# First attention pass with its tiles streamed past 64 feature and 32 ones columns

### What does this kernel compute?

```python
def _batchnorm(x, gamma, beta):
    m = jnp.mean(x, axis=0)
    v = jnp.var(x, axis=0)
    return (x - m) * jax.lax.rsqrt(v + EPS) * gamma + beta
def _mlp_block(x, Wm, bm, g, b):
    h = jax.nn.elu(x @ Wm.T + bm) + x
    return _batchnorm(h, g, b)
...
Xw = jnp.einsum('hnd,hde->hne', Xh, W)          # 4 heads of 64
f1 = jnp.einsum('hnd,hd->hn', Xw, V[:, 0, :, 0])
f2 = jnp.einsum('hnd,hd->hn', Xw, V[:, 1, :, 0])
sig = jax.nn.sigmoid(f1[:, :, None] + f2[:, None, :])
att = _masked_softmax(local_pattern[None] * sig, lmask)
Xa = jnp.einsum('hij,hjd->hid', att, Xw)
Xc = Xa.transpose(1, 0, 2).reshape(n, F)
Xn = _batchnorm(Xc, enc_bn_gamma, enc_bn_beta)
emb = _mlp_block(Xn, enc_mlp_W, enc_mlp_b, enc_mlp_bn_gamma, enc_mlp_bn_beta)
Yh = emb.reshape(n, H, D).transpose(1, 0, 2)
Y = jnp.einsum('hij,hjd->hid', att, Yh)
Y = jnp.einsum('hnd,hed->hne', Y, W)
Yc = jax.nn.elu(Y.transpose(1, 0, 2).reshape(n, F))
out = _mlp_block(Yc, dec_mlp_W, dec_mlp_b, dec_mlp_bn_gamma, dec_mlp_bn_beta)
```

### What does the change do?

Streamed tiles, three buffer pairs, folded batch norms, early decode.

In the first pass a step now takes a pair of heads. `attend` loads 64 features as weights and streams the tile past them, then streams it again past 32 columns of ones, at four places of the array, for the sums. Three pairs of tile buffers rotate instead of two. xT is loaded half by half and most of its products move into the first ten steps; the degree products move into steps 20 to 27. The transposes to feature-major go. The scale of the first batch norm of the encode goes into the encode weights, its shift into a bias; those of the second into the head weights and a bias of the decode. The decode of the first pair of heads starts before the end of the second pass.

```diff
+        x_t = [f1[:, 3, :], w_flat[:, 0:N]]
+        xc = f1[:, 1::2, :]
+        tiles = [[att[:, 0, :], att[:, 1, :]], [att[:, 2, :], att[:, 3, :]], [early[:, 0, :], early[:, 1, :]]]
...
+            sp.dma_start(x_t[0], xT[0:P, :]).then_inc(in_x[0], 16)
+            sp.wait_ge(in_x[0], 16)
+            sp.dma_start(adj_row[:, 0, :], adjT[0:P, :]).then_inc(adj_in[0], 16)
+            sp.dma_start(x_t[1], xT[P:2 * P, :]).then_inc(in_x[1], 16)
+            for t in range(STEPS):
+                if t + 2 < NB:
+                    sp.wait_ge(adj_cast, t + 1)
+                    sp.dma_start(adj_row[:, t % 2, :], adjT[(t + 2) * P:(t + 3) * P, :]).then_inc(adj_in[t % 2], 16)
+                sp.wait_ge(mask_done, 4 * t + 4)
+                sp.dma_start(odd_heads[t:t + 1].rearrange("o p n -> p (o n)"), tiles[t % SLOTS][1])\
+                    .then_inc(spilled[t % SLOTS], 16)
...
-            moving(0)
-            moving(1)
...
+                if t >= SLOTS:
+                    act.wait_ge(att_done, t - SLOTS + 1)
+                    if h2:
+                        act.wait_ge(spilled[t % SLOTS], 16 * (t // SLOTS))
+                h = 2 * pair + h2
+                act.activation(tiles[t % SLOTS][h2], f1[:, h, :], ACT.Tanh, scale=0.5,
+                               bias=f2_half[:, j, h:h + 1]).then_inc(tanh_done, 1)
...
+            for t in range(STEPS):
+                for h2 in range(2):
+                    tanh(t, h2)
+                for h2 in range(2):
+                    exp(t, h2)
...
+            for k in range(7):
+                encode_parts(k)
+            keep_emb((0, 1))
+            encode_parts(7)
+            keep_emb((2, 3, 4, 5))
+            even_tanh(2)
+            even_exp(2)
+            keep_emb((6, 7))
...
+            def encode_join():
+
+                for k in range(8):
...
+                    v.scalar_tensor_tensor(e, e, 1.0, enc_r[:, k % 2, :], ALU.min, ALU.add).then_inc(enc_sum, 1)
...
+                    v.scalar_tensor_tensor(cols, cols, bn_a[:, c:c + 1], e, ALU.mult, ALU.add).then_inc(elu_done, 1)
+                    if k:
+                        v.wait_ge(elu_done, k)
+                        bn_measure(xc, k - 1)
...
+            for t in range(STEPS):
+                if t < NB:
+                    cast(t)
+                mask(t, 0)
+                if t == NB:
+                    take_raw()
+                mask(t, 1)
+                if 1 <= t <= 10:
+                    keep_fill(2 * t + 2)
+                    keep_fill(2 * t + 3)
...
+            mask_even(0)
+            invert_sums(1)
             v.wait_ge(in_w, 48)
-            for k in range(8):
-                v.wait_ge(kept["xcT"], k + 1)
-                last = bn_measure(feat_1, k, heads_first=True)
-            batchnorm(feat_1, G_ENC, B_ENC, last)
-            mask_even(0)
-            v.wait_ge(spilled[1], 16 * NB)
-            last = elu_join("enc", feat_2, feat_1, measure=True)
-            batchnorm(feat_2, G_ENC2, B_ENC2, last)
...
+            for i in range(NC):
+                normalise(1, i)
+                if i:
+                    v.wait_ge(xc_ready, NC + i)
+                    bn_measure(xc, NC + i - 1, heads_first=True)
+            v.wait_ge(xc_ready, 2 * NC)
+            power = bn_variance(bn_measure(xc, 2 * NC - 1, heads_first=True))
+            step(bn_affine(power, G_ENC, B_ENC, bn_a, bn_b))
+            for c in range(FB):
+                v.tensor_scalar(w_enc[:, c, :], w_all[:, W_ENC, c, :], bn_a[:, c:c + 1], None, ALU.mult).then_inc(enc_scaled, 1)
...
+            mask_even(1)
+            power = bn_variance(encode_join())
+            mask_even(2)
...
+            elu_join("yw", yT, None, heads_first=True, chunks=range(NC), early_tmp=True)
             take_pair(1)
-            self_loops(ALU.add)
-            elu_join("yw", feat_2, None, heads_first=True)
-            last = elu_join("dec", feat_1, feat_2, measure=True)
-            batchnorm(feat_1, G_DEC, B_DEC, last)
+            elu_join("yw", yT, None, heads_first=True, chunks=range(NC, 2 * NC))
+            last = elu_join("dec", feat_1, yT, measure=True)
+            batchnorm(feat_1, G_DEC, B_DEC, last, meanwhile=lambda: self_loops(ALU.add))
...
-                        mm = pe.matmul(ps[:, HEAD_BANKS * (k % 2) + b // PER_BANK, o:o + MOVING],
-                                       att_tile(k)[:, :, b * P:(b + 1) * P], mov_s[:, k, :],
-                                       start=False, stop=True, skip_group_check=True)
-                    mm.then_inc(att_free, 1)
...
+                for g in range(2):
+                    pe.wait_ge(mask_done, 4 * t + 3 + g)
+                    for n in (2 * g, 2 * g + 1):
+                        for h2 in range(2):
+                            h = 2 * pair + h2
+                            pe.matmul(ps[h2 * D:(h2 + 1) * D, n, :], yh[:, j, h * D:(h + 1) * D],
+                                      tiles[t % SLOTS][h2][:, n * CH:(n + 1) * CH], start=j == 0, stop=j == NB - 1,
+                                      skip_group_check=True)
+                    for q in range(4):
+                        n, h2 = 2 * g + q // 2, q % 2
+                        mm = pe.matmul(ps[32 * q:32 * q + 32, 4 + 2 * pair + g, :], ones_f[:],
+                                       tiles[t % SLOTS][h2][:, n * CH:(n + 1) * CH], start=j == 0, stop=j == NB - 1,
+                                       skip_group_check=True)
+                mm.then_inc(att_done, 1)
...
-            heads_to_features()
-            for k in range(NC):
-                rinv_to_rows(0, k, kept["xcT"], k + 1)
...
+            feature_product("enc", w_enc, xc, first=enc_ready)
+            for i in range(NC - 1):
+                pe.wait_ge(elu_done, FB * (i + 1))
+                for k in (2 * i, 2 * i + 1):
+                    pe.wait_ge(kept["enc"], k + 1)
+                    to_nodes(k)
+            combine(0)
```

More of the change, by code:

```diff
@@ L175, in gnn_stack @@
         mask_done = sem("mask_done")
[L176 to L179, removed]
+        spilled = [sem(f"spilled{s}") for s in range(SLOTS)]
         odd_in = [sem(f"odd_in{s}") for s in range(4)]
@@ L236, in chunk_bank @@
             return FB * ((i + 2) % NC)
[L238 to L243, removed]
         STEPS = 2 * NB
+        FILLS = 24
+        PASS = 2 * STEPS
+        MASKS = 4 * STEPS
+        EMB_MEASURED = 2 * NG + 2
+        SPILLS = [len(range(k, STEPS, SLOTS)) for k in range(SLOTS)]
         block = ctx.enter_context(nc.Block())
@@ L263, in _ @@
[L263 to L274, removed]
@@ L371, in attention @@
[L371 to L407, removed]
@@ new lines, in tanh @@
+            def tanh(t, h2):
+                pair, j = divmod(t, NB)
+                if t == 0 and h2 == 0:
+                    act.wait_ge(kept["f1"], NC)
+                elif t == 0:
+                    act.wait_ge(f1_kept, NC)
+                elif j == 0:
+                    act.wait_ge(fill_kept, 16 + NC * (h2 + 1))
+                if j % 2 == 0 and h2 == 0:
+                    act.wait_ge(f2_kept, 8 * pair + j // 2 + 1)
+                if t >= SLOTS:
[5 more added lines that the diff above has]
+                               bias=f2_half[:, j, h:h + 1]).then_inc(tanh_done, 1)
@@ L409, in even_tanh, with exp @@
+            def exp(t, h2):
+                act.wait_ge(tanh_done, 2 * t + h2 + 1)
+                tile = tiles[t % SLOTS][h2]
+                act.activation(tile, tile, ACT.Exp, scale=0.5).then_inc(exp_done, 1)
             def even_tanh(u):
                 pair, j = divmod(u, NB)
-                if u >= 4:
+                if u < 2:
+                    act.wait_ge(att_done, STEPS - 2)
+                    act.wait_ge(spilled[2], 16 * SPILLS[2])
+                elif u == 2:
+                    act.wait_ge(elu_done, 8)
+                elif u == 3:
+                    act.wait_ge(full["emb"], 8)
+                    act.wait_ge(var_ready, EMB_MEASURED)
+                else:
@@ L420, in even_exp, with elu_parts @@
                 act.activation(even_tile(u), even_tile(u), ACT.Exp, scale=0.5).then_inc(exp_done, 1)
[L422 to L429, removed]
             elu_n = 0
-            def elu_parts(st, bias):
+            def elu_parts(st, biases, chunks=range(8), early_tmp=False):
                 nonlocal elu_n
-                for k in range(8):
-                    b = par[:, bias, k % FB:k % FB + 1] if bias is not None else 0.0
+                for k in chunks:
+                    b = biases(k)
                     act.wait_ge(full[st], k + 1)
@@ L595, in mask_tile, with cast, mask @@
+            def cast(t):
+                v.wait_ge(adj_in[t % 2], 16 * (t // 2 + 1))
+                v.tensor_copy(adj_t[:, t, :], adj_row[:, t % 2, :]).then_inc(adj_cast, 1)
+                v.wait_ge(adj_cast, t + 1)
+            def mask(t, h2):
+                v.wait_ge(exp_done, 2 * t + h2 + 1)
+                tile = tiles[t % SLOTS][h2]
```

(174 more changed lines are left out.)

470 lines of the change are left out of this document (198 added, 272 removed).

### What did one profiled run look like?

How to read it: one execution, slowest core, us unless ns; L and a number is a source line. 1 busy time by engine, 2 the same in 40 slices (tenths; PEclk the granted TensorE clock), 3 DMA queues, 4 the chain that set the end, 5 groups by cost and what they waited for, 6 DMA issues and landing times.

```text
span 902.4 us, 12778 instructions
## 1 busy us (share of the span) xinstructions
PE 872.2 (97%) x4984; PEld 680.6 (75%) x4990; DVE 597.1 (66%) x942; ACT 521.9 (58%) x415; POOL 72.6 (8%) x105
## 2 busy tenths in 40 slices
PE   8999999999999999999999999989999999989995
PEld 5799999999995733322357886778888888878884
DVE  2887778666669856676795445486878688765233
ACT  4889999999996679998539432010111101135530
POOL 1011122111100031000011000000000000000000
PEclk9999999999999999999999999999999999999998
DMA  5477775433332178876100000000000000000001
GB/s 209 164 283 288 285 285 209 165 139 139 139 145 89 74 253 287 305 288 233 52 1 0 1 1 1 0 1 1 1 1 0 1 1 1 1 0 1 24 24 46
DMA packets 17798, 93.35 MB, mean 103 GB/s; under 512 B 1888, under 2 KB 7008, under 8 KB 7136
## 3 DMA queue, kind: packets, MB, share of 16 engines
q1 hardware_dynamic: 16784, 90.58, 26.8%
q10 hardware_dynamic: 976, 2.24, 0.7%
HBM read 57.16 MB, written 35.65 MB: 103 GB/s over the span
## 4 chain that ended last, share of the span: by engine, by line
issue 47%; PE 37%; ACT 10%; DVE 4%; DMA 1%; POOL 0%; SPq 0%; POOLq 0%; DVEq 0%
PE ps L1055 25%; PE ps L1089 3%; ACT big L414 3%; ACT x_now L420 2%; ACT x_now L414 2%; ACT big L420 2%; PE ps L952 2%; PE ps L1008 2%; PE ps L1034 2%; DMA x_now<-in_xT 1%; DVE big L686 1%; PE ps L1017 1%; PE ps L973 1%; PE ps L984 1%; DVE bn_st L653 0%
## 5 line engine op out<-in xcount | busy, mean ns | idle before, releaser
L1055 PEld LDWEIGHTS ps<-mov_s,big 128*128 128x128 f32 x2048 | 231.0, 192 | 5.6 <-DVE big L596 3.1
L1055 PE MATMUL ps<-mov_s,big 128*128 128x96 f32 x2048 | 234.0, 276 | 0.2 <-DVE big L596 0.2
L596 DVE TENSOR_TENSOR big<-big,adj_t 128x1024 f32<-128x1024 f32 x128 | 149.5, 1227 | 58.8 <-ACT big L393 58.0
L545 ACT ACTIVATE f_all<-f_all 128x1024 f32<-128x1024 f32 x32 | 33.8, 1057 | 207.6 <-DVE f_all L892 205.8
L388 ACT ACTIVATE big<-f_all,f_half 128x2048 f32<-128x2048 f32 x64 | 124.8, 1993 | 7.2 <-PE ps L1055 6.6
L393 ACT ACTIVATE big<-big 128x2048 f32<-128x2048 f32 x64 | 118.4, 1899 | 0.0
L1290 PE MATMUL ps<-node_a,f_all 128*128 128x257 f32 x512 | 115.5, 383 | 2.5 <-ACT f_all L545 2.5
L1263 PE MATMUL ps<-big 128*128 128x256 f32 x512 | 111.8, 379 | 0.0
L1290 PEld LDWEIGHTS ps<-node_a,f_all 128*128 128x128 f32 x512 | 97.5, 192 | 17.1 <-issue 2.7
L1263 PEld LDWEIGHTS ps<-big 128*128 128x128 f32 x512 | 96.7, 190 | 12.9
L504 ACT ACTIVATE wide<-adj_t 128x1024 fp32r<-128x1024 bf16 x64 | 65.7, 1074 | 44.2 <-PE ps L1189 35.2
(11 more groups left out here) (162 smaller groups left out, 1024.3 us busy)
## 6 DMA issues: line engine op xcount, KB each, us to landing
odd_heads<-big SPq DMA_DIRECT2D x32, 1024.0 KB, 3.9
node_a<-in_adjT SPq DMA_DIRECT2D x16, 1024.0 KB, 6.0
f_all<-odd_heads SPq DMA_DIRECT2D x16, 1024.0 KB, 4.8
big<-odd_heads SPq DMA_DIRECT2D x16, 1024.0 KB, 4.8
x_now<-in_xT SPq DMA_DIRECT2D x2, 1024.0 KB, 7.8
x_now<-in_x SPq DMA_DIRECT2D x1, 2048.0 KB, 9.5
out<-x_now SPq DMA_DIRECT2D x4, 512.0 KB, 2.9
w_all<-in_weights ACTq DMA_DIRECT2D x1, 1792.0 KB, 8.2
```

The source lines that it names most:

```text
L596: v.tensor_tensor(tile[:, :, o:o + N // 2], tile[:, :, o:o + N // 2], row[:, :, o:o + N // 2], ALU.mult).then_inc(mask_done, 1)
L1055: mm = pe.matmul(ps[:, HEAD_BANKS * (k % 2) + b // PER_BANK, o:o + MOVING], att_tile(k)[:, :, b * P:(b + 1) * P], mov_s[:, k, :], start=Fa ...
```

### What were the times without the change?

| what | us |
|---|---|
| median of 3 executions (lowest, highest) | 905.97 (905.83, 906.73) |
| the profiled execution, its own time | 904.26 |
| its span | 902.40 |
| busy in the span: TensorE, VectorE, ScalarE | 872.2, 597.1, 521.9 |
| chain: both halves of xT have landed | 11.04 |
| chain: first product of the first pass starts | 28.54 |
| chain: last product of the first pass ends | 268.95 |
| chain: first product of the second pass starts | 313.97 |
| chain: last product of the second pass ends | 431.80 |
| chain: transposes behind the last batch norm start | 465.48 |

### What did the forecast say?

ScalarE was taken to bound both passes; from 906 us, 11 (first pass end), 14 (encode) and 4 (decode) come off and 4 (second pass) is added, giving 881, with small waits 882 us, range 870 to 895.

### Did it help?

The edit saved 1.4% of the run time.

The changed kernel takes 893.45 us as the median of 4 executions (890.35 to 896.40), against 905.90 us before (905.37 to 906.73): the ratio is 0.9861, with a 95% interval of 0.9827 to 0.9896. The profiled execution is the fastest of the four: it took 890.35 us, its span is 888.5 us, so the two spans differ by 13.9 us where the medians differ by 12.5.

| point | before | after | stretch ending there, after minus before |
|---|---|---|---|
| last product of the first pass ends | 268.95 | 262.2 | -6.7 |
| first product of the second pass starts | 313.97 | 299.1 | 36.9 for 45.0: -8.1 |
| last product of the second pass ends | 431.80 | 419.9 | 120.8 for 117.8: +3.0 |
| transposes behind the last batch norm start | 465.48 | 449.9 | 30.0 for 33.7: -3.7 |
| end of the span | 902.4 | 888.5 | 438.6 for 436.9: +1.7 |

A forecast was written before the change was run, and what follows sets the result against it.

The forecast's parts named there:

- TensorE gets cheaper and the pass gets no shorter per step: First pass, two tiles: TensorE falls from 7.40 us to about 5.3 us, while ScalarE sets 32 x 7.4 = 237 us.
- way to a slower end: First pass: 32-column products not side by side, TensorE 10.7 us per step, pass grows by 105 us, time near 985 us.
- Just bearable behind three buffer pairs: First pass: VectorE needs about 7.4 us per step for four masks, a cast and, in steps 1 to 10, the fills.
- The pass ends at 258 us: End of the first pass: near 258 us instead of 269, minus 11, from a start with less waiting for xT and its products.
- The way to the first combine takes 31 us: Encode, from first pass to first combine: about 31 us instead of 45, paced by VectorE's joins, minus 14.
- a lower clock as a danger: First pass: a TensorE idling a quarter of each step could be granted a lower clock; no size given.
- The second pass loses 4 us of its head start: Second pass: stays bound by ScalarE up to its last exp, but loses some of its head start, plus 4 us.
- The decode saves 4 us: Decode: half of the first ELU is done early and the self loops hide behind the power, minus 4 us.

### Why the prediction came out right, with a gain half as large

The prediction gave 882 us (870 to 895) for a kernel that took 905.9; it takes 893.45. Direction and range held, but of the 24 us forecast 12.5 came. The range held by 1.5 us, and one of the four executions (896.40 us) lies above it. The chances were 0.90 for faster and 0.02 for the same; if less than 2% counts as the same, the measured 1.4% (ratio 0.9861) is the outcome that was given 0.02. Point by point:

- **TensorE gets cheaper and the pass gets no shorter per step: right.** The forecast was 5.3 us of TensorE per step and 7.4 us of ScalarE. Measured: 8 feature products in 1.87 us and 8 ones products in 1.00, so 5.74 us, and steps of 7.39 us on ScalarE, without a gap, up to 139 us. With the ones products left out of 28 of the 32 steps, 56 us of TensorE work, the kernel took only 5.6 us less (ratio to the kernel before 0.9799 for 0.9861). The forecast's way to a slower end, 32-column products that do not run side by side, did not come: four at once is what 1.00 us for eight shows. The Trainium skill, TensorEngine Tiling (Array Packing), section Key Properties, says that tiles of the array work in parallel and that a change of tiling mode drains the array. The trace agrees with the first; for the second it has 1.87 us for eight feature products in this pass, and 1.00 for eight ones products, with two changes of width per half step, against 3.60 us for sixteen feature products in the second pass, where the width stays. If four at once take as long as two at once do there (0.45 us), a half step without changes is 1.80 + 0.90 us, and what 2.87 us leave is an estimate of under 0.1 us per change.
- **"Just bearable behind three buffer pairs": right, and worth more than said.** With two pairs the kernel took 905.2 us, the ratio to before 1.0001: ScalarE waited for TensorE 15 times, 15.9 us in all up to 262 us, and the first pass ended at 279.6 us, later than the 268.95 us of the old form. The new form alone, which takes two tiles as one unit and holds both until the products of both are done, would have lost time in the pass; the third pair makes it a gain. VectorE had more room than forecast: it was busy for 94.3 of the 110 us from 30 to 140 us, 6.3 us per step, where about 7.4 was forecast.
- **The pass ends at 258 us: 4 us too early.** It ended at 262.2. The forecast took ScalarE as the limit to the end. At step 16 the banks of the first pair must be copied out before TensorE may go on; it stood 4 us and came back with eight products in 3.33 us instead of 1.87; then sums, degree products (1.83 us in each of eight steps) and weight products filled the 1.65 us that a step leaves, so it never caught up. It ended 10.6 us behind ScalarE's last exp, where it was 7.0 before the change. ScalarE's last exp itself came 10.3 us earlier (at 251.6 us for 261.9): 2.8 us from a first tanh at 13.06 us for 15.90, most of the rest since it no longer waits for TensorE's products to free the buffers (7.2 us before). The 2.8 us are in part luck of the profiled execution: in five runs of edits that leave the start alone the first tanh came at 13.2, 13.3, 14.9, 15.3 and 15.8 us. With most degree products left out the lag was 8.3 us, with most ones products left out 7.6 us.
- **The way to the first combine takes 31 us: this is the step that failed most.** It took 36.9 us for 45.0 before, minus 8.1 where minus 14 was forecast. The count of the work was about right, but it took full clock for granted. The sums, the batch norm and the scaling leave TensorE idle for some 7 of the 16 us from 262 to 278 us, the rest being short products, and the granted clock is 0.50 from 275 to 280 us: the encode product took 16.79 us for 13.73. With products of zeros in the gaps the clock stayed at 1.00, the product took 13.98 us, the way to the first combine 31.9 us, and the kernel 884.3 us, 5.5 us less (ratio to the kernel before on the same chip 0.9800 for 0.9861; this includes more such products at the change of pairs). The Trainium skill, TensorE: Matmul & The Clock Gate, Part 1, tells of a gate that halves the 2.4 GHz clock of an engine that has not been busy; the two profiles agree, 0.50 behind the idle stretch and 1.00 where it was filled. The prediction named a lower clock as a danger, but in the pass, and not in the stretch where the change itself takes the products away. The kernel before already showed such a dip there: a granted clock of 0.50 from 306 to 308 us, behind products that stream one column each, though TensorE counted as busy all the while.
- **The second pass loses 4 us of its head start: right,** it took 3.0 us longer (120.8 for 117.8), 1.2 us of them a stall of ScalarE behind the head products that were put in step 21 (with these back at the end it took 119.6 us).
- **The decode saves 4 us: right,** 30.0 us for 33.7. With the early half put back to the end that stretch took 33.1 us, and the kernel 5.4 us more (ratio 0.9921 for 0.9861). Net of the stall in the second pass, the trace shows 1.8 us of these for the early half.
- **Nothing forecast:** the stretch behind, code left alone, took 1.7 us longer; the granted clock from 540 to 600 us was 0.97 in that profile and 1.00 before. The same code took 435.1 to 439.9 us over eight profiles, so the 1.7 us lie inside its scatter.

The main cause of the 12.5 us (13.9 between the two profiled spans) is the way between the two passes, 8.1 us shorter. From the end of the encode product to the first product of the second pass it is 3.7 us for 19.6, since degree products, weight products, the turning of the inverted sums and a part of the transposes are off that way; 4.7 us more ahead of the product and 3.1 us more in it, at the lower clock, are the price. The second cause is a first pass that ends 6.7 us earlier, as ScalarE runs it behind three pairs of buffers without waiting for TensorE; 2.8 us of it are the earlier first tanh, which scatters from run to run. That the pass needs the third pair is shown by its removal, which cost 12.7 us. The share of the way between the passes is read from the two traces; how much each piece that was moved or folded brought was not run alone. Loading xT by halves could not be told from the scatter of the start.

### What carries over to other kernels?

When an engine off the limit gets cheaper, count what the other engines need per step first: here two engines stood within 1% of each other, and the saving went mostly into slack that could take up serial work. A form that holds its buffers longer needs one more of them, or it gives everything back. And when a change takes TensorE's work out of a serial stretch, allow for a halved clock at the start of the products behind it (here 3.1 us on a product of 13.7 us), or fill the gap with products of zeros.

### What did the runs show of the hardware?

- Four 32-column fp32 products with tiles of their own run side by side: eight of them with 512 columns streamed take 1.00 us, eight of 64 columns, two at once, 1.87 us.
- The granted clock can fall while TensorE counts as busy: it was 0.83 from 266 to 268 us and 0.50 from 268 to 270 us in the changed kernel, with TensorE busy for 1.80 and 2.00 us of these; ahead of them were short products and waits of 1.4 and 0.7 us. In the kernel before it was 0.50 from 306 to 308 us, behind one-column products and without a wait. Twenty-seven products of zeros in the gaps held it at 1.00 from 260 to 280 us.
- An idler TensorE is a slower one: with the ones products left out TensorE was busy for 77 us between 30 and 140 us, for 102 us in the changed kernel; the granted clock there was 0.93 for 1.00, and the mean feature product took 692 ns for 604. Part of a saving on an engine off the limit is lost in this way, unseen until that engine is the limit.
- The start scatters: the twelve warming products ahead of f1 took between 2.6 and 4.0 us, and the first tanh came between 13.1 and 15.8 us, in kernels whose start is the same code.
